# A step of a pipelined graph and expert layer with the edge sum and two groups of transposes in another order

### What is the reference?

```python
edge_index = jnp.stack([src, dst])
x = x + gnn(_layernorm(x), edge_index, W, b)        # relu(segment_sum(norm * (xn @ W.T + b)[row], col))
x = x + ffn(_layernorm(x)[None], ...)[0]
# ffn: top-2 of 8 gates; h = relu(x @ W1[e] + b1); y = h @ W2[e] + b2; plus half of a shared expert
```

### What was edited?

In a step TensorE now takes T1, the edge sum, T2 and T3, in this order, and then the products as before. ScalarE takes high2 ahead of high3. VectorE takes gate_index (which finds the indices of the top gates) ahead of low3.

```diff
@@ ScalarE, step
                 if s.exists():
                     high1(s)
+                if s.back(S_T2).exists():
+                    high2(s.back(S_T2))
                 if s.back(S_T3).exists():
                     high3(s.back(S_T3))
-                if s.back(S_T2).exists():
-                    high2(s.back(S_T2))
@@ TensorE, step
                 if s.exists():
                     T1(s)
+                if s.back(-1).exists():
+                    edge_sums(s.back(-1))
+                if s.back(S_T2).exists():
+                    T2(s.back(S_T2))
                 if s.back(S_T3).exists():
                     T3(s.back(S_T3))
-                if s.back(S_T2).exists():
-                    T2(s.back(S_T2))
-                if s.back(-1).exists():
-                    edge_sums(s.back(-1))
@@ VectorE, step
+                if g.exists():
+                    gate_index(g)
                 if s.back(S_T3).exists():
                     low3(s.back(S_T3))
-                if g.exists():
-                    gate_index(g)
```

### What did one profiled run look like?

The page is one execution under the profiler, slowest core; times in us unless marked ns, Lnnn a source line. Parts: engine busy times, 40 slices in busy tenths (PEclk is TensorE's granted clock), DMA queues, the critical chain, the costliest instruction groups (busy, mean ns, idle before and its releaser), DMA issues.

```text
span 673.0 us, 14693 instructions
## 1 busy us (share of the span) xinstructions
PE 633.6 (94%) x3677; PEld 546.9 (81%) x3677; DVE 529.4 (79%) x1657; ACT 350.9 (52%) x723; POOL 433.5 (64%) x1138
## 2 busy tenths in 40 slices
PE   2756999999999999999999999999999999999996
PEld 2534888888888888888888888888888888888884
DVE  7989688888788877888877887788778877887764
ACT  1336566655565555665455555555555545554531
POOL 5456778878788887887755555555555555555552
PEclk9979899999999999999999999999999999999999
DMA  7430444554444455454433342233333433331011
GB/s 177 132 110 16 143 132 158 161 170 148 141 141 141 144 174 167 155 164 162 145 94 95 111 123 94 94 115 117 97 94 109 119 100 94 109 113 61 33 47 51
DMA packets 45867, 79.94 MB, mean 119 GB/s; under 512 B 11190, under 2 KB 11319, under 8 KB 45842
## 3 DMA queue, kind: packets, MB, share of 16 engines
q1 hardware_dynamic: 44082, 73.90, 34.9%
q0 software_dynamic: 1760, 5.77, 2.7%
HBM read 48.34 MB, written 31.31 MB: 118 GB/s over the span
## 4 chain that ended last, share of the span: by engine, by line
PE 85%; DVE 7%; POOL 3%; ACT 2%; issue 2%; DMA 0%; SPq 0%; ACTq 0%; POOLq 0%; DVEq 0%
PE bank L974 68%; PE bank L999 6%; PE bank L968 5%; PE bank L959 2%; PE bank L1016 2%; DVE both L1152 1%; PE bank L1017 1%; DVE both L1167 1%; DVE st L1194 1%; DVE hot_own L1234 1%; POOL rstd L558 1%; DMA cst<-constants_dram 0%; DVE g_stats L1207 0%; DVE hL L1321 0%; POOL g_rstd L536 0%
## 5 line engine op out<-in xcount | busy, mean ns | idle before, releaser
L974 PE MATMUL bank<-wH,split 128*128 128x512 f32 x632 | 212.5, 397 | 0.0
L974 PE MATMUL bank<-w1H,split 128*128 128x296 f32 x632 | 142.0, 299 | 0.3 <-DVE split L1316 0.3
L974 PEld LDWEIGHTS bank<-wH,split 128*128 128x128 f32 x632 | 119.8, 190 | 25.5
L807 ACT ACTIVATE w_nat<-both,shift,scale 128x512 f32<-128x512 f32 x79 | 64.5, 816 | 135.0 <-POOL shift L568 135.0
L974 PE MATMUL bank<-wL,split 128*128 128x512 f32 x316 | 125.7, 398 | 0.0
L974 PEld LDWEIGHTS bank<-w1H,split 128*128 128x128 f32 x632 | 106.6, 188 | 5.1 <-issue 0.9
L800 ACT ACTIVATE both<-bank,dis 128x512 f32<-128x512 f32 x79 | 54.4, 688 | 107.1 <-PE bank L974 107.1
L618 POOL TENSOR_TENSOR both<-both,xr 128x512 f32<-128x512 f32 x79 | 101.8, 1289 | 1.4
L610 POOL TENSOR_TENSOR pick<-same,gw 128x16 f32<-128x16 f32 x79 | 17.1, 216 | 112.4 <-DVE same L1345 111.0
L974 PE MATMUL bank<-w1L,split 128*128 128x296 f32 x316 | 88.3, 299 | 0.0
L1331 DVE COPY lg<-bank 128x8 f32<-128x8 f32 x79 | 13.2, 167 | 88.8 <-PE bank L974 88.2
(11 more groups left out here) (192 smaller groups left out, 1364.9 us busy)
## 6 DMA issues: line engine op xcount, KB each, us to landing
xr<-in_x_dram SPq DMA_DIRECT2D x78, 256.0 KB, 2.7
out_dram<-both SPq DMA_DIRECT2D x78, 256.0 KB, 2.1
win<-edge_rows SPq DMA_DIRECT2D x73, 258.0 KB, 2.8
edge_rows<-staged SPq DMA_DIRECT2D x18, 516.0 KB, 2.7
w_nat<-in_L_gnn_W_dram SPq DMA_DIRECT2D x1, 1024.0 KB, 7.4
edge_rows<-first_rows SPq DMA_DIRECT2D x2, 512.0 KB, 5.2
w_nat<-in_L_ffn_W_dram SPq DMA_DIRECT2D x4, 128.0 KB
w_nat<-in_L_ffn_W_dram SPq DMA_DIRECT2D x1, 512.0 KB
```

The lines of the kernel that those rows point to most:

```text
L807: nc.scalar.activation(z1[:, q, :], x1[:, t.c % RING, :], ACT.Identity, bias=shift[:, 1, q:q + 1], scale=scale[:, 1, q:q + 1]).then_inc(s_ ...
L974: last = mm(out, l, r, start=(i == 0), stop=(i == len(groups) - 1))
```

### What were the times without the change?

| | before |
|---|---|
| median of 3 runs | 675.5 us (674.25 to 675.73) |
| profiled execution: time, span | 674.82 us, 673.0 us |
| TensorE matmuls busy | 633.6 us (94%) |
| VectorE busy | 529.4 us (79%) |
| GpSimd busy | 433.5 us (64%) |
| ScalarE busy | 350.9 us (52%) |
| chain that ended last | PE 85%, VectorE 7%, GpSimd 3% |

### What was expected?

The prediction took TensorE to bound the steady state, and added 1.8 us for staged steps and 1.2 us for the drain to 675.5 us: 678.5 us, range 675.0 to 682.0.

### What happened to the run time?

Run time stayed within half a per cent, up by 0.34%.

The kernel after takes 677.59 us (median of 7 runs, 677.43 to 678.24), the kernel before in the same session 675.33 us (674.25 to 676.35). The ratio is 1.0034, with a 95% interval of 1.0025 to 1.0043: slower by 2.3 us.

What follows compares the result with a forecast made beforehand.

Steps and rivals of the forecast that it cites:

- Any order of the transposes costs TensorE the same, and plain steps lose nothing: Plain steady steps: any order of transposes and edge sum costs TensorE about the same, and 40 such steps cost nothing.
- The other way out: Transposes' weight loads hide better behind the edge matmul, saving 0.05 us in each of 79 steps: 673 us; chance of faster 0.12.
- The edge sum's move matters little: TensorE's block of transposes and edge sum, 405.49 to 406.93: any order of it should cost about the same.
- Low3, VectorE's part of T3's split, is held up by high3 and delays the statistics behind it: Plain step: high3 ends near 408.1, low3 holds VectorE there, and statistics begin some 0.4 us later than 408.08.
- idle ahead of high2: ScalarE in a plain step: high2 has to wait for T2 until about 407.1, and high3 ends near 408.1.
- The staged steps lose 1.8 us, at 0.1 us in every second step: Steps staging edge rows have no spare: a later GpSimd chain may cost 0.1 us in half of 36, about 1.8 us.
- The drain loses 1.2 us, 0.6 us in each of two steps by F2's wait for low3's output hL: Drain: F2 waits for hL; two steps that have T2 too get about 0.6 us longer each, 1.2 us.

### Why was the prediction right, and where it was not?

The main cause of the 2.3 us is ScalarE's new order: the high part of T3 now stands behind that of T2, and whoever needs it waits. With only ScalarE's order put back in the kernel after, it took 675.89 us against 675.54 us before, a difference inside its interval (1.0006, 0.9997 to 1.0016).

The loss falls in two places, in about equal parts. One is the 30 steps that stage edge rows (+1.34 us between the two traces). They come in pairs, as one set of edge rows takes two steps; a pair takes 15.37 us before, 15.46 us after, and 15.36 us with ScalarE's order put back. The other is the drain, from the last T1 to the end (+1.37 us); there the order of ScalarE is about half, and the rest goes with T3's later place on TensorE and with VectorE's exchange (0.18 us of drain by itself). That ScalarE's exchange would cost as much by itself, with T3 still ahead of T2, is not shown.

**Any order of the transposes costs TensorE the same, and plain steps lose nothing: right.** A plain step takes 7.50 us in both kernels, and 41 of them 307.74 and 307.69 us. The other way out, weight loads that hide better behind the edge sum, would have shown here, and did not.

**The edge sum's move matters little: right for this change.** Moved alone it gave 674.34 us against 674.71 us, an interval that holds 1. (In the code the edge sum of step s is that of tile s+1, not s-1: T1 needs it only in the next step.) With T2 ahead of T3 its place does matter: with it put back last in the kernel after, the time was 1.0051 of that before in place of 1.0034, and the 41 plain steps took 308.81 us in place of 307.69.

**Low3, VectorE's part of T3's split, is held up by high3 and delays the statistics behind it: right, but smaller.** The forecast was 0.4 us in a plain step; it was 0.18 us (2.77 us behind T1 in place of 2.59). ScalarE did not idle ahead of high2 as supposed, since T2 was done when high1 ended: high2 started at 408.22, and high1 ran from 407.75 to 408.32.

**The staged steps lose 1.8 us, at 0.1 us in every second step: nearly the measured sum, 1.34 us, or 0.09 us in a pair.** The path was right, from low3 by the statistics and GpSimd to z1 with no spare time, but no working led to the 0.1 us, and that it came so close is partly luck. In a staged pair the statistics moved by only 0.04 us, not the 0.4 us of the forecast, and some 0.04 us of the pair's 0.09 us arise elsewhere, as said below.

What failed is the evidence. The prediction read the lost slack from T2's waits for z1, the rows that T2 transposes. Those waits went from 3.0 us in 12 to 9.2 us in 28, which is 6.2 us more wait for 1.3 us more time. With ScalarE's order back they were still 7.9 us in 28, and the pair of steps was back at 15.36 us; with the edge sum alone moved in the kernel before they fell to 0.7 us in 2, and the pair was 15.34 us. The row does not even count all the steps in which z1 holds T2: in both kernels T2 starts 0.05 us behind the end of z1 in 25 of the 30 staged steps, and 0.24 us in the other five.

In these steps TensorE is not what sets the pace. It needs 15.00 us for a pair, which is what two plain steps with the same matmuls take, and a loop through GpSimd, ScalarE and VectorE takes 15.37 us before and 15.46 us after; where TensorE waits out the difference is set by its order, how long is not. The Trainium skill says in "Perfetto Trace Analysis", section "Optimization Strategies", that when the matmul engine is idle one should "optimize those engines that are blocking the critical path". This case agrees: the pace moved with ScalarE's order, and not with the count of TensorE's waits.

**Why gate_index went ahead of low3.** Alone in the kernel before, this exchange costs nothing that shows in the time (674.69 against 674.71 us). Beside the new order of the high parts it fills VectorE's wait: with low3 put back ahead of it the kernel took 679.49 us against 674.71 us, and the pair 15.53 us.

**The drain loses 1.2 us, 0.6 us in each of two steps by F2's wait for low3's output hL: the sum is right, 1.29 us, its make-up only in part.** With the old order in the drain alone the time was 676.02 us against 674.71 us, and the stretch from the last T1 to the end went back from 36.31 to 34.92 us. From the first transpose of its step F2 started 0.48 and 0.31 us later (2.46 and 2.29 us behind it in place of 1.98 in both), 0.79 us in all. The other 0.50 us the prediction did not have: the first transpose of the second step came 3.84 us behind F2's start in place of 3.34. T2 of that step waits for z1 in both kernels; before, T3 stood ahead of it and filled the wait, and now T2 stands first and z1 also comes later (it ends 6.25 us behind the first transpose of the step before, in place of 5.89, as the statistics are 0.34 us later there). So the sum came out partly by luck. With ScalarE's order back the drain took 35.65 us.

What stays open: of a pair's 0.09 us some 0.04 us arise at the even step's pick, GpSimd's product of the gate weights with the chosen experts, which takes longer in the kernel after. No run changed that alone. With the edge sum put back last the pick took 0.22 us again and the pair 15.43 us in place of 15.46, which fits, but that run moved T2 too.

### What carries over to other kernels?

Before a wait is priced, ask whether its engine sets the pace there: take the length of a step from the starts of one operation, compare it with that engine's own work in a step (here 15.00 us in a pair of 15.37), and follow the loop of the engines that have no spare time. When the order of producers is exchanged, look for the consumers that lie in such a loop, and price the stretches with and without other work under way (fill, steady state, drain) apart: here the plain steady state hid all, and the drain, a few steps long, took half of the loss.

### What did the runs show of the hardware that was not expected?

GpSimd's pick (a product over 128 x 16 values) took 0.21 to 0.22 us in all steps of the kernel before, but 0.26 to 0.28 us in 10 of the 15 staged pairs of the kernel after, each time in the even step, where it started 0.13 to 0.15 us into VectorE's window one-hot (the comparison that builds the matrix for an edge sum, 0.33 us). In the timeline of the kernel after:

```profile
220.78 0.33 DVE L1298 TENSOR_SCALAR hot<-cst,win 128x128 fp32r<-128x128 f32 x1
...
220.92 0.26 POOL L610 TENSOR_TENSOR pick<-same,gw 128x16 f32<-128x16 f32 x1
```

With the old order in the drain alone, where the staged steps are those of the kernel after, a start 0.12 to 0.14 us into it gave 0.27 to 0.29 us. Where it started 0.29 to 0.30 us into the one-hot it took 0.21 to 0.22 us (ScalarE's order put back; VectorE's exchange alone), and also where it started with the one-hot (low3 put back ahead) or up to 0.03 us into it (the edge sum put back last):

```profile
205.48 0.33 DVE L1298 TENSOR_SCALAR hot<-cst,win 128x128 fp32r<-128x128 f32 x1
205.51 0.22 POOL L610 TENSOR_TENSOR pick<-same,gw 128x16 f32<-128x16 f32 x1
```

So it is not overlap as such, but a start in the middle of the other's run. The Trainium skill, "SBUF — State Buffer", section "SBUF: two separate sides", tells of a port pair that VectorE and GpSimd share: for a VectorE operation that uses this pair (one in a two-port mode, or one with two inputs in SBUF), the one that starts first keeps it for its whole instruction. No run here shows whether the one-hot is such an operation. If it were, a pick that starts 0.14 us into it would wait for the rest, some 0.19 us (an estimate from the two lines above), and one that starts 0.03 us into it some 0.30 us; measured were 0.04 to 0.06 us and nothing. So these numbers do not show that lock, and the cause stays open.
